# Attention with both heads of a pair in one ScalarE activation of 1,024 columns, from a pair of adjacent PSUM banks

### What is the reference?

```python
z = jnp.einsum('bhid,bhjd->bhij', q, k) / np.float32(np.sqrt(HEAD_DIM))
mask = jnp.tril(jnp.ones((l, l), dtype=bool), k=-1)
lom = jnp.where(mask, -jax.nn.softplus(z), 0.0)
s = jnp.flip(jnp.cumsum(jnp.flip(lom, axis=-1), axis=-1), axis=-1) - lom
att = jnp.where(mask, jnp.exp(jax.nn.log_sigmoid(z) + s), 0.0)
o = jnp.einsum('bhij,bhjd->bhid', att, v)
```

### What was edited?

The two heads' score banks become one PSUM tensor of two banks for each parity of jb; `texp`, `sp` and `att` tiles hold both heads side by side (1,024 columns). One generator issues both heads. Where c0 is 0, each of the three activations is one instruction over both heads; where c0 > 0 it is one for each head, as before, on the shared tiles. On TensorE a step's order goes from value, score (head 0), value, score (head 1) to value, value, score, score. A dependency is tracked for each tile, so what reads the shared `att` or `sp` tile waits for all that was written to it. The number and size of matmuls, and the places of the projection units, stay.

```diff
+    zpair = [nc.alloc_psum_tensor("zp0", [128, 1024], F32), None]
...
+    zpair[1] = nc.alloc_psum_tensor("zp1", [128, 1024], F32)
...
-    t_texp = [sb(f"texp{i}", [128, QT], BF16, s2) for i in range(2)]
-    t_sp = [sb(f"sp{i}", [128, QT], BF16, s2) for i in range(4)]
-    t_att = [sb(f"att{i}", [128, QT], BF16, s2) for i in range(4)]
+    t_texp = [sb(f"texp{i}", [128, 2 * QT], BF16, s2) for i in range(2)]
+    t_sp = [sb(f"sp{i}", [128, 2 * QT], BF16, s2) for i in range(2)]
+    t_att = [sb(f"att{i}", [128, 2 * QT], BF16, s2) for i in range(2)]
...
-    def gen_head(hp, hs):
+    def gen_headpair(hp):
...
         def emit_att_o(pjb, qt, jbmax):
...
-            Sc.op("ACT", lambda sc, psl=psl, ppz=ppz, c0=c0: sc.activation(
-                t_att[psl][:, c0:QT], pbank[ppz][:, c0:QT], AF.Exp),
-                reads=[pr[ppz]], writes=[res(f"att{psl}")])
+            if c0 == 0:
+                Sc.op("ACT", lambda sc, zp=zp: sc.activation(
+                    t_att[zp][:], zpair_ap[zp][:], AF.Exp),
+                    reads=[pr[(0 if zp == 0 else 6)], pr[(0 if zp == 0 else 6) + 1]],
+                    writes=[res(f"att{zp}")])
+            else:
+                for hs in range(2):
+                    Sc.op("ACT", lambda sc, zp=zp, hs=hs, c0=c0: sc.activation(
+                        t_att[zp][:, 512 * hs + c0:512 * hs + 512],
+                        zpair_ap[zp][:, 512 * hs + c0:512 * hs + 512], AF.Exp),
+                        reads=[pr[(0 if zp == 0 else 6) + hs]], writes=[res(f"att{zp}")])
             oc0 = 0 if first else c0
+            for hs in range(2):
...
+                    reads=[rvtok, res(f"att{zp}")], writes=[pr[po]])
...
             for jb in range(jbmax, -1, -1):
...
+                if c0 == 0:
+                    Sc.op("ACT", lambda sc, zp=zp: sc.activation(
+                        t_texp[zp][:], zpair_ap[zp][:], AF.Exp),
+                        reads=[zres[0], zres[1]], writes=[res(f"texp{zp}")])
+                    Sc.op("ACT", lambda sc, zp=zp: sc.activation(
+                        t_sp[zp][:], t_texp[zp][:], AF.Ln, bias=1.0),
+                        reads=[res(f"texp{zp}")], writes=[res(f"sp{zp}")])
...
                 yield
                 if pend is not None:
                     emit_att_o(pend, qt, jbmax)
                 if jb > 0:
-                    emit_z(jb - 1, qt)
+                    emit_z(jb - 1, qt, 0)
+                    emit_z(jb - 1, qt, 1)
                 yield
...
-        gens = [gen_head(hp, 0), gen_head(hp, 1)]
...
+        for _ in gen_headpair(hp):
```

More of the change, by code:

```diff
@@ L238, in close_scope @@
         scope.close()
-    pbank = [nc.alloc_psum_tensor(f"pb{i}", [128, 512], F32) for i in range(8)]
+    zpair = [nc.alloc_psum_tensor("zp0", [128, 1024], F32), None]
+    pL_t = nc.alloc_psum_tensor("pbL", [128, 512], F32)
+    poA_t = nc.alloc_psum_tensor("pboA", [128, 512], F32)
+    pqkv_t = nc.alloc_psum_tensor("pbq", [128, 512], F32)
+    poB_t = nc.alloc_psum_tensor("pboB", [128, 512], F32)
+    zpair[1] = nc.alloc_psum_tensor("zp1", [128, 1024], F32)
+    pbank = [zpair[0].ap()[:, 0:512], zpair[0].ap()[:, 512:1024], pL_t.ap(),
+             poA_t.ap(), pqkv_t.ap(), poB_t.ap(),
+             zpair[1].ap()[:, 0:512], zpair[1].ap()[:, 512:1024]]
     pr = [res(f"pb{i}") for i in range(8)]
-    pb_bf = [p.ap().bitcast(BF16) for p in pbank]
+    pb_bf = [pbank[i].bitcast(BF16) for i in range(8)]
+    zpair_ap = [zpair[0].ap(), zpair[1].ap()]
+    zpair_res = [(pr[0], pr[1]), (pr[6], pr[7])]
     OUT_rb = [res(f"out_rb{i}") for i in range(16)]
@@ L515, in gen_qkv, with emit_z @@
                 yield
-    def gen_head(hp, hs):
+    def gen_headpair(hp):
         par = hp % 2
-        zb = ZB[hs]
-        PO = PO_[hs]
-        p0 = 64 * hs
         t_q, t_k, t_vtok = t_q2[par], t_k2[par], t_vtok2[par]
         rq, rk, rvtok = res(f"q{par}"), res(f"k{par}"), res(f"vtok{par}")
[L524 to L532, removed]
-            Dd = jb - 4 * qt
-            c0 = c0_of(jb, qt)
-            Sc.op("PE", lambda t, jb=jb, qt=qt, p0=p0, pz=pz, c0=c0, t_k=t_k, t_q=t_q: t.matmul(
-                pbank[pz][:, c0:QT],
+        PO_BANK = {0: 3, 1: 5}
+        def emit_z(jb, qt, hs):
+            zp = jb % 2
+            pz = (0 if zp == 0 else 6) + hs
+            Dd = jb - 4 * qt
+            c0 = 128 * max(Dd, 0)
+            h0 = 512 * hs
+            p0 = 64 * hs
+            Sc.op("PE", lambda t, jb=jb, qt=qt, p0=p0, zp=zp, h0=h0, c0=c0: t.matmul(
+                zpair_ap[zp][:, h0 + c0:h0 + QT],
                 t_k[p0:p0 + 64, jb * 128:(jb + 1) * 128],
@@ L541, in emit_z @@
             if Dd >= 0:
-                Sc.op("PE", lambda t, pz=pz, c0=c0: t.matmul(
-                    pbank[pz][:, c0:c0 + 128], t_idb[:], t_mneg[:],
+                Sc.op("PE", lambda t, zp=zp, h0=h0, c0=c0: t.matmul(
+                    zpair_ap[zp][:, h0 + c0:h0 + c0 + 128], t_idb[:], t_mneg[:],
                     start=False, stop=True, skip_group_check=True),
@@ L547, in emit_att_o @@
         def emit_att_o(pjb, qt, jbmax):
-            ppz, psl = zb[pjb % 2], sbase + pjb % 2
-            c0 = c0_of(pjb, qt)
+            zp = pjb % 2
+            c0 = 128 * max(pjb - 4 * qt, 0)
             first = (pjb == jbmax)
-            Sc.op("ACT", lambda sc, psl=psl, ppz=ppz, c0=c0: sc.activation(
-                t_att[psl][:, c0:QT], pbank[ppz][:, c0:QT], AF.Exp),
-                reads=[pr[ppz]], writes=[res(f"att{psl}")])
-            oc0 = 0 if first else c0
[L555 to L560, removed]
+            if c0 == 0:
[9 more added lines that the diff above has]
+                        reads=[pr[(0 if zp == 0 else 6) + hs]], writes=[res(f"att{zp}")])
@@ new lines, in emit_att_o @@
+            oc0 = 0 if first else c0
+            for hs in range(2):
+                po = PO_BANK[hs]
+                p0 = 64 * hs
+                Sc.op("PE", lambda t, zp=zp, pjb=pjb, p0=p0, oc0=oc0, first=first, po=po, hs=hs: t.matmul(
+                    pbank[po][0:64, oc0:QT],
+                    t_vtok[:, pjb * 128 + p0: pjb * 128 + p0 + 64],
+                    t_att[zp][:, 512 * hs + oc0:512 * hs + 512],
+                    start=first, stop=True, skip_group_check=not first),
+                    reads=[rvtok, res(f"att{zp}")], writes=[pr[po]])
@@ L562, in gen_head @@
         for qt in range(NQT):
             jbmax = 4 * qt + 3
-            Sc.op("DVE", lambda v, lsb=lsb: v.memset(lsb[:], 0.0), writes=[rlsb])
-            c0m = c0_of(jbmax, qt)
+            for hs in range(2):
+                Sc.op("DVE", lambda v, hs=hs: v.memset(t_lsb[hs][:], 0.0), writes=[res(f"lsb{hs}")])
+            c0m = 128 * max(jbmax - 4 * qt, 0)
             if c0m > 0:
-                fsl = sbase + jbmax % 2
-                Sc.op("DVE", lambda v, fsl=fsl, c0m=c0m: v.memset(t_att[fsl][:, 0:c0m], 0.0),
-                      writes=[res(f"att{fsl}")])
@@ L570, in gen_head @@
-            emit_z(jbmax, qt)
+                fzp = jbmax % 2
+                for hs in range(2):
+                    Sc.op("DVE", lambda v, fzp=fzp, hs=hs, c0m=c0m: v.memset(
+                        t_att[fzp][:, 512 * hs:512 * hs + c0m], 0.0),
+                        writes=[res(f"att{fzp}")])
+            emit_z(jbmax, qt, 0)
+            emit_z(jbmax, qt, 1)
             pend = None
             for jb in range(jbmax, -1, -1):
[L573 to L582, removed]
+                zp = jb % 2
+                zres = zpair_res[zp]
+                Dd = jb - 4 * qt
+                c0 = 128 * max(Dd, 0)
+                if c0 == 0:
[5 more added lines that the diff above has]
+                        reads=[res(f"texp{zp}")], writes=[res(f"sp{zp}")])
+                else:
+                    for hs in range(2):
+                        Sc.op("ACT", lambda sc, zp=zp, hs=hs, c0=c0: sc.activation(
+                            t_texp[zp][:, 512 * hs + c0:512 * hs + 512],
+                            zpair_ap[zp][:, 512 * hs + c0:512 * hs + 512], AF.Exp),
+                            reads=[zres[hs]], writes=[res(f"texp{zp}")])
+                        Sc.op("ACT", lambda sc, zp=zp, hs=hs, c0=c0: sc.activation(
+                            t_sp[zp][:, 512 * hs + c0:512 * hs + 512],
+                            t_texp[zp][:, 512 * hs + c0:512 * hs + 512], AF.Ln, bias=1.0),
+                            reads=[res(f"texp{zp}")], writes=[res(f"sp{zp}")])
@@ L586, in gen_head @@
                 if jb > 0:
-                    emit_z(jb - 1, qt)
+                    emit_z(jb - 1, qt, 0)
+                    emit_z(jb - 1, qt, 1)
                 yield
[L589 to L595, removed]
-                        start=False, stop=True, skip_group_check=True),
-                        reads=[res("ones1"), rlsb], writes=[pr[pz]])
@@ L598, in gen_head @@
[L598 to L605, removed]
+                for hs in range(2):
+                    pz = (0 if zp == 0 else 6) + hs
+                    h0 = 512 * hs
```

(29 more changed lines are left out.)

### What did one profiled run look like?

How to read it: one execution, slowest core, us unless ns; L and a number is a source line. 1 busy time by engine, 2 the same in 40 slices (tenths; PEclk the granted TensorE clock), 3 DMA queues, 4 the chain that set the end, 5 groups by cost and what they waited for, 6 DMA issues and landing times.

```text
span 8332.0 us, 82373 instructions; the slowest of 8 cores (8247.7 to 8332.0 us)
## 1 busy us (share of the span) xinstructions
PE 6242.2 (75%) x18740; PEld 1771.4 (21%) x18740; DVE 2681.7 (32%) x4660; ACT 3077.2 (37%) x5650; POOL 854.0 (10%) x1617
## 2 busy tenths in 40 slices
PE   2223678799999999999999978377667757766775
PEld 0001212222222222222222223111211221122212
DVE  7211222222222222222222211266056416613650
ACT  0000345355555444555545610244044314513540
POOL 0011211111001111000110010100100010011001
PEclk9856665666655666665566568688978788878888
DMA  2000547510000000000000024211521251133115
GB/s 76 13 5 9 57 55 88 71 12 8 7 7 7 8 8 7 6 7 6 8 8 1 1 74 120 63 56 48 164 74 56 73 156 56 56 111 119 48 40 174
DMA packets 222117, 408.87 MB, mean 49 GB/s; under 512 B 141576, under 2 KB 144032, under 8 KB 215760
## 3 DMA queue, kind: packets, MB, share of 16 engines
q0 software_dynamic: 200592, 353.00, 19.6%
q1 hardware_dynamic: 20784, 50.47, 1.9%
q10 hardware_dynamic: 272, 0.14, 0.0%
HBM read 451.83 MB, written 85.07 MB: 64 GB/s over the span
## 4 chain that ended last, share of the span: by engine, by line
PE 55%; DMA 17%; DVE 11%; issue 9%; ACT 5%; another core or an unknown queue 2%; DVEq 1%; ACTq 0%; SPq 0%; POOL 0%; POOLq 0%
PE pb L492 7%; PE pb L555 7%; PE pb L535 6%; PE pb L594 6%; PE pb L589 6%; PE pb L599 5%; DMA cd<-scr_cd 5%; DVE gu L784 4%; PE pb L773 3%; PE pb L886 3%; PE pb L770 3%; DMA wv<-WvT 2%; ACT g L776 2%; DMA xp<-x 2%
## 5 line engine op out<-in xcount | busy, mean ns | idle before, releaser
L603 DVE TENSOR_TENSOR lsb<-lsb,pb 1x512 bf16<-1x512 bf16 (+3 forms) x1152 | 673.6, 585 | 1810.4 <-PE pb L599 1795.7
L577 ACT ACTIVATE texp<-pb 128x512 bf16<-128x512 f32 (+3 forms) x1280 | 681.4, 532 | 1322.1 <-PE pb L542 716.6
L784 DVE TENSOR_TENSOR gu<-g,pb 128x512 bf16<-128x512 bf16 x1408 | 957.3, 688 | 354.8 <-PE pb L780 113.2
L776 ACT ACTIVATE g<-pb 128x512 bf16<-128x512 f32 x1408 | 839.8, 597 | 507.7 <-PE pb L770 356.3
L551 ACT ACTIVATE att<-pb 128x512 bf16<-128x512 f32 (+3 forms) x1280 | 661.8, 525 | 713.0 <-PE pb L594 708.7
L580 ACT ACTIVATE sp<-texp 128x512 bf16<-128x512 bf16 (+3 forms) x1280 | 723.7, 565 | 120.3 <-ACT texp L577 4.1
L555 PE MATMUL pb<-att,vtok 128*64 128x512 bf16 (+2 forms) x1280 | 708.2, 565 | 36.4 <-ACT att L551 36.2
L773 PE MATMUL pb<-zu,cgu 128*128 128x512 bf16 x1408 | 590.2, 419 | 138.2 <-DVE gu L784 127.8
L886 PE MATMUL pb<-cd,zd 128*128 128x512 bf16 x2048 | 496.0, 391 | 236.8 <-DMA cd<-scr_cd 231.8
L589 PE MATMUL pb<-sp,tri 128*128 128x512 bf16 (+3 forms) x1280 | 659.8, 515 | 0.1
L535 PE MATMUL pb<-q,k 64*128 64x512 bf16 (+3 forms) x1280 | 654.1, 511 | 0.0
(11 more groups left out here) (138 smaller groups left out, 4501.3 us busy)
## 6 DMA issues: line engine op xcount, KB each, us to landing
cd<-scr_cd POOLq DMA_DIRECT2D x256, 512.0 KB, 4.8
cgu<-scr_cgu POOLq DMA_DIRECT2D x136, 704.0 KB, 4.5
scr_cgu<-CguT POOLq DMA_DIRECT2D x32, 704.0 KB, 83.1
x<-x SPq DMA_DIRECT2D x16, 1024.0 KB, 6.1
scr_cd<-CdT POOLq DMA_DIRECT2D x32, 512.0 KB, 80.8
xp<-x SPq DMA_DIRECT2D x64, 256.0 KB, 3.5
out<-op SPq DMA_DIRECT2D x64, 256.0 KB, 2.5
out<-yst POOLq DMA_DIRECT2D x16, 1024.0 KB, 7.8
```

What stands on the lines that cost most here:

```text
L776: Sc.op("ACT", lambda sc, c=c, g=g: sc.activation(g[:, c * QT:(c + 1) * QT], pbank[b1][:, 0:QT], AF.Silu), reads=[pr[b1]], writes=[rg_])
L784: Sc.op("DVE", lambda v, c=c, g=g, gu=gu: v.tensor_tensor(gu[:, c * QT:(c + 1) * QT], g[:, c * QT:(c + 1) * QT], pbank[b2][:, 0:QT], op=AL ...
```

### How long did it take before?

| | |
|---|---|
| time, median of 3 runs | 8291.2 us (8281.96 to 8353.36) |
| profiled execution, its time | 8333.65 us |
| profiled execution, span of its slowest core | 8332.0 us |
| TensorE matmul busy | 6242.2 us (75%) |
| ScalarE busy | 3077.2 us (37%) |
| VectorE busy | 2681.7 us (32%) |
| 2,000 to 3,000 us (attention): TensorE, ScalarE busy, granted clock | 954.27 us, 516.66 us, 0.64 |
| 4,900 us to the end (behind attention): TensorE busy, granted clock | 2352.70 us, 0.82 |

### What happened to the run time?

The edit cost 0.81% of the run time.

The changed kernel took 8414.73 us (median of 26 runs, 8348.26 to 8511.43), the kernel before, timed beside it, 8343.95 us (26 runs, 8272.93 to 8431.08). The ratio is 1.0081, 95% interval 1.0055 to 1.0107: slower, by a quarter of what was forecast. It leaves out the runs in which one die of the chip was in its slower state (8511.43 us is one), and so it differs a little from that of the two medians. The profiled execution has a span of 8353.0 us on its slowest core.

What follows compares the result with a forecast made beforehand. TensorE was taken to bound attention steps without projection work; 264 us for merged steps and an estimated 40 us for diagonal steps were added, giving 8,590 us (299 over 8,291), range 8,420 to 8,720.

Steps and rivals of the forecast that it cites:

- TensorE bounds the attention steps without projection work, ScalarE's saving buys nothing: Attention loop after a period's projection matmuls: TensorE busy throughout, ScalarE 16 of 24 us, so cheaper activations alone gain nothing.
- Now both value matmuls wait for one wide Exp: Merged attention step: one head's att-Exp no longer runs under the other's matmuls; the wide one runs from about 4.95 to 6.05 us.
- Four matmuls 2.2 us: Start of a merged step, counted from the first value matmul: four matmuls take 2.2 us, then texp and Ln until 4.5.
- Forecast step 6.15 us: Merged attention step without projection work: about 6.15 us, 0.75 more than before.
- Some 22 merged steps of each period: Steps with no projection work to fill the gap, in 16 periods: 0.75 us more each, 264 us in all.
- The diagonal steps, an estimated 40 us: Diagonal steps of attention: value matmuls now wait for both heads' Exps, adding an estimated 40 us.
- The clock won't pay it back: Attention stretches: TensorE idle time shouldn't raise the clock enough; one stretch busy 18.6 of 24 us had only 0.54.
- The way to the other side that was named, a rising clock: Merged steps: idle TensorE lets the clock rise, ScalarE sets about 4.9 us, 176 us gained, 8,115 us; faster by over 1%: 0.09.
- Where projection matmuls fill the gaps I expect no change: Attention steps with projection matmuls in the gaps: no change in time expected.

### Why was the prediction wrong: the wide Exp cost what was forecast, the new order gave most of it back?

The main cause of the measured 0.8% is the wide att-Exp, the last activation of a step, now one instruction for both heads: both value matmuls wait for it and TensorE idles 0.75 us in each full step and 1.27 us in the last step of a query tile. With that one activation split again for each head, and nothing else in the full steps changed, the kernel took 8193.33 us, ratio 0.9845 to the kernel before, where the changed kernel has 1.0081. That loss is larger than 0.8% because the change also holds a gain, which the prediction missed.

Point by point:

- **TensorE bounds the attention steps without projection work, ScalarE's saving buys nothing: right.** ScalarE's busy time fell by 194.5 us (3077.2 to 2882.7) and the kernel got slower. The widths came out as sized (1.02 and 1.056 us). This doesn't show that the wide texp and Ln cost nothing or save nothing in every arrangement: with only att split the step was 4.71 us, with all three split 4.88 us, so wide texp and Ln shorten the full step there, where the loop through ScalarE binds once they are narrow. The whole kernels don't show it: 8193.33 us with wide texp and Ln, 8151.26 with all narrow, ratios 0.9845 and 0.9793 with overlapping intervals; the second also lets each head wait for its own activations alone at the diagonal.
- **"Now both value matmuls wait for one wide Exp": right.** The idle row of 0.75 us ended by att is there in each full step, and it went to nothing when att alone was split.
- **"Four matmuls 2.2 us": wrong, and the step that failed.** It priced the order value, value, score, score like value, score, value, score. Measured, the four took 1.51 us in the new order and 2.18 us with the old order put back under wide activations. The two heads' score matmuls have 64 rows each, head 0 on partitions 0 to 63 and head 1 on 64 to 127; side by side they run in one slot (two in 0.54 us), with a value matmul between them each takes its own. That the different partitions are what allows it was not tried; two scores on the same half stood in no run. The rest, 0.14 us, is the value pair, whose second starts 0.40 us after the first, while its weights load beside it. The Trainium skill, "TensorE: Matmul & The Clock Gate", Part 3, says that matmuls with a small contraction placed in distinct row groups run concurrently; the trace agrees for two of 64 rows, 0.54 us for both, and the two ran at once only as neighbours in the instruction order.
- **The step and the total follow.** Forecast step 6.15 us; with the scores apart 6.18 us and 8641.38 us, ratio 1.0379 (the forecast 8,590 us is 1.036 of 8291.2). The changed kernel's step is 0.67 us shorter, 5.51 us; on 22 x 16 steps this is 236 us, which is the missed term. The two kernels differ by 227 us.
- **"Some 22 merged steps of each period", all priced alike: the last step of a query tile is another.** It has no next scores and fewer other matmuls to run beside the Exp, so the side-by-side scores give it nothing: it grew from 3.14 to 4.45 us, whether the scores stood apart or not. Less the 0.19 us that the copy behind it comes sooner, this is 1.1 us in each of tiles 2 to 4, some 54 us over 16 pairs. The 0.12 us of the 18 full steps in tiles 3 and 4 come to some 35 us.
- **The diagonal steps, an estimated 40 us: about right.** The stretch at the diagonal grew by 1.74 us in the fourth query tile (17.99 to 19.73) and by 0.34 in the third, and the first tile, nearly all diagonal, by 0.6: 2.7 us a pair, some 43 us for 16 pairs. Letting each head wait only for its own narrow activations gave back 1.83 us in the fourth tile, 0.38 in the third and about 1.5 in the first; in the total the difference lay within the intervals (1.0064 against 1.0081).
- **The clock won't pay it back: right.** The granted clock was 0.50 in these stretches with TensorE busy 24.00 of 24 us, 21.01 of 24 us and 47.96 of 48 us alike. The way to the other side that was named, a rising clock, didn't occur. The real one was the order, and it wasn't named.
- **"Where projection matmuls fill the gaps I expect no change": nearly.** The second query tile took 62.2 us after and 63.3 before (medians over all cores), and it was shorter on every core, by about 1 us or more. On the slowest core before it took 67.2 us: there some pairs have 62 to 65 us at a mean granted clock of 0.90 to 0.93, and others 70 to 73 us at 0.76 to 0.79. What lowers the clock in those isn't known. Such pairs are why, in the profiled executions, attention ended only 30 us later on the slowest core (4880.6 against 4850.3 us); over all eight cores it ended 69 us later on average, which fits the 71 us between the two medians. A small matter beside it: of the 23 projection units only twelve have 16 matmuls, the others load weights or hold two transposes, so the last full steps of this tile have little projection work too.

### What carries over to other kernels?

Before two heads' activations are merged, look for what the split did for the schedule: a narrow last activation let one head's matmuls run under the other's Exp, and the merged one put 0.75 us of idle TensorE into each full step and 1.27 us into each tile's last, where little other work is left. Keep the one that the next matmul waits for split. Merging the others (texp and Ln here) shortened the full step from 4.88 to 4.71 us, but no gain in the whole kernel was shown. And when a change moves instructions, price the order as well: two 64-row score matmuls on different partition halves took one slot side by side and two slots apart, and the new order alone, most of it this slot, was worth 2.1% of this kernel.

### What did the runs show of the hardware that was not expected?

- Two matmuls of 64 rows x 512 columns on partitions 0 to 63 and 64 to 127 took 0.54 us together when adjacent (same start in all 344 pairs), and 0.54 us each with a 128-row matmul between them, at a clock of 0.50.
- Two adjacent 128x64 value matmuls started 0.40 to 0.43 us apart at a clock of 0.50 where the second had nothing to wait for, most other neighbours 0.54 us; the weights of the second were loaded (0.13 to 0.15 us) while the first ran.
- TensorE's granted clock was 0.50, the lower level of 1.2 GHz, through stretches in which it was busy all the time with attention matmuls (24.00 of 24 us in the kernel before, 47.96 of 48 us with att alone split), of which six in ten have one row, one column or 64 rows; with projection matmuls of 128 rows and 128 columns between them the three windows shown had 0.81, 0.82 and 0.98 (TensorE busy 23.17, 20.24 and 23.37 of 24 us). The Trainium skill, "TensorE: Matmul & The Clock Gate", Part 1, gives a busy array the full clock; this trace doesn't agree, and busy time alone didn't bring it. Which property of the matmuls matters was not tried.
- One activation over two adjacent PSUM banks (128x1024) took 1.02 us against 0.60 us for 128x512: 0.18 us less than two apart.
